# A selective scan on one core: half of each step's update made on TensorE in the last group, with its readouts by halves, the scan state carried in the ring, and some attention work moved to other slots

## The chip, the cores and the metric

The kernel runs on one core of one Trainium2 chip. The metric is the device time of one execution in microseconds (us), from the core's first to its last work; lower is better.

## The reference, cut to what matters

Two layers are added to `x` (32 sequences of 128 tokens by 512 channels) in turn. The first is an attention layer (16 heads, softmax, output projection plus a skip path). The second is a state-space layer on 1024 inner channels with 16 states; its core is a scan over the 128 tokens:

```python
xr, gate = jnp.split(x @ W_in.T, 2, axis=-1)
xc = silu(depthwise_conv(xr + t_emb)); xn = layernorm(xc)
Bm, Cm, dt = jnp.split(xn @ W_xproj.T, 3, axis=-1)
Ad = 1.0 + (tanh(dt @ W_dt.T + b_dt) * 0.01) * -tanh(A_log)
Bd = Bm * jnp.minimum(norm(xn), 1.0)
def step(h, inputs):                       # h: (batch, 16 states, 1024 channels)
    ad, bd, xt, ct = inputs
    h = jnp.clip(h * ad[:, :, None] + bd[:, :, None] * xt[:, None, :], -10.0, 10.0)
    return h, jnp.einsum('bd,bdh->bh', ct, h)
y = ys + D * xn
return y * silu(gate) @ W_out.T
```

The clip makes the scan sequential: 128 steps for each sequence, all in fp32.

## The kernel before

**Scan layout.** Eight sequences (a group, `GB = 8`) times 16 states fill the 128 partitions; the free axis holds the 1024 channels. There are four groups of 128 steps. A block is 16 steps (`BT`), so there are 32 blocks (`NJ`). Steps are scaled by the running product of the decays (`cum`), so that one step is one VectorE instruction, a saturating add of 128x1024 (`TENSOR_ADD_SAT`, L638, in the trace `CUSTOM_DVE_ANT_0`): new state = clamp(old state + update). States go round a ring of `RING = 6` entries. The update of a step is the token's row of `xn` broadcast over the 16 states by a DMA of 512 KB into one of four buffers `xb` (`x_rows`, L279), then scaled in place by the step coefficient on ScalarE (`update`, L451). TensorE reads four states at a time (`quad`, L945): for each half of 512 channels four matmuls against block-diagonal `c_bd`, in four column tiles of the array, accumulate `y` in the PSUM tile `py`. At the start of each block but a group's first VectorE copies and rescales the carried state (L625), and `cum` begins again at 1.

**Pipeline.** One software pipeline of 44 iterations (`ITERS`) of 16 slots; each engine runs its own list in program order and semaphores tie the lists together. In iteration `i` layer norm is at sequence `i`, attention at `i-1`, the inner layer (projection, convolution, norm) at `i-2`, coefficients at `i-3`, the block's derived coefficients at block `i-10` (slots 13 and 14), the scan at block `i-11`, the gated output at block `i-12`. So iterations 0 to 10 have no scan, 11 to 32 have everything, and from about 34 on only scan and output are left; the last group, blocks 24 to 31, is scanned in iterations 35 to 42.

**PSUM.** The six banks `pa`, `pi`, `ps0` to `ps3` are each handed from use to use in a fixed order (`BANKS`); a user waits until the one before has been copied out (`begin`, `emptied`). `p0` to `p3` are the transposed attention weights in `ps0` to `ps3`; `c0`, `c1` (transposed convolution output) follow `p2`, `p3` in `ps2`, `ps3`; `pv` follows `p0`.

```python
def x_rows(step):
    ...
    sp.wait_ge(s_h, max(step - XBUF + 1, 0))
    ...
    sp.dma_start(xb[buf][:], src).then_inc(s_xb[buf], 16)
```

## Time and profile before

| | |
|---|---|
| time, median of 3 runs | 2145.52 us (2142.11 to 2145.95) |
| time of the profiled execution | 2142.95 us |
| its span, first to last instruction | 2141.2 us |
| busy in the span: TensorE / VectorE / ScalarE / GpSimd | 1879.6 / 1673.1 / 1165.8 / 566.6 us |
| granted TensorE clock, mean | 0.961 of full |

The span is cut into stages by the pipeline: set-up and the iterations without scan (to about 442 us), 22 iterations with everything, two that run out, and eight iterations of scan and output alone (about 1801 to 2118 us), then one last output. Busy shares differ much between these stages, so they are read stage by stage. PE is TensorE, DVE VectorE, ACT ScalarE, POOL GpSimd, SP the engine that issues all DMAs. Every fp32 matmul stands in the trace as two records.

### The profile page before, as it was taken

The page shows a single profiled execution, that of the slowest core. Times are in us where ns is not written, and L with a number is a line of the kernel's source. Part 1 is how long each engine was busy: PE and PEld are TensorE (multiplying, and loading weights), DVE is VectorE, ACT ScalarE, POOL GpSimd, SP SyncE. Part 2 cuts the span into 40 slices and gives each one's busy share as a digit, 9 for nine tenths or more (in the row PEclk, how much of TensorE's full clock was granted, in tenths as well). Part 3 has the DMA queues.
Part 4 walks back from the last instruction along what each step waited for, and adds up shares of the span by engine and source line. Part 5 has one row for each costly group of instructions (what it writes and reads, how often), then busy time and mean ns, then how long its engine had stood idle before and what let it go on. Part 6 is the DMA issues. An engine that isn't in the chain of part 4 may idle for free.

```text
span 2141.2 us, 37910 instructions
## 1 busy us (share of the span) xinstructions
PE 1879.6 (88%) x14340; PEld 1284.2 (60%) x14340; DVE 1673.1 (78%) x2843; ACT 1165.8 (54%) x2448; POOL 566.6 (26%) x486
## 2 busy tenths in 40 slices
PE   5888888799999999999999999999999976776676
PEld 4786778676667666666666666666666642222222
DVE  3556655689888888889988888888888887777774
ACT  4334333466655556666666655555666654555543
POOL 1122121223333232223233333333223222122121
PEclk9999999999999999999999999999999997888888
DMA  7020011167677766667776767676676778999995
GB/s 281 21 60 32 31 48 44 43 182 197 186 196 198 195 183 186 185 193 203 190 196 185 196 189 198 196 189 188 184 187 192 196 194 226 248 243 232 239 239 143
DMA packets 128165, 370.08 MB, mean 173 GB/s; under 512 B 27360, under 2 KB 28384, under 8 KB 127088
## 3 DMA queue, kind: packets, MB, share of 16 engines
q1 hardware_dynamic: 127984, 367.66, 62.8%
q8 instruction: 115, 1.88, 0.4%
q14 instruction: 66, 0.54, 0.1%
HBM read 333.26 MB, written 34.34 MB: 172 GB/s over the span
## 4 chain that ended last, share of the span: by engine, by line
PE 54%; issue 18%; DVE 14%; ACT 8%; POOL 3%; DMA 2%; SPq 0%; POOLq 0%; DVEq 0%; ACTq 0%
PE pi L841 18%; PE pa L841 10%; PE pa L972 8%; DVE ring L638 5%; PE pa L848 5%; PE ps L834 5%; DVE xc L713 4%; PE py L945 4%; ACT xc L495 2%; ACT prob L476 2%; PE ps L866 2%; PE ps L889 2%; DVE x_t L682 1%; PE ps L921 1%; POOL zb L400 1%
## 5 line engine op out<-in xcount | busy, mean ns | idle before, releaser
L638 DVE CUSTOM_DVE_ANT_0 ring<-ring,xb,top 128x1024 f32<-128x1024 f32 x512 | 734.4, 1434 | 53.7 <-ACT xb L451 42.7
L451 ACT ACTIVATE xb<-xb,bq 128x1024 f32<-128x1024 f32 x512 | 583.8, 1145 | 210.2 <-DMA xb<-xn_d 207.9
L945 PE MATMUL py<-ring,c_bd 128*32 128x512 f32 x2048 | 277.6, 664 | 126.6 <-DVE ring L638 126.5
L367 POOL TENSOR_TENSOR prob<-prob,rinv 128x512 f32<-128x512 f32 x128 | 134.1, 1050 | 587.8 <-DVE rinv L675 587.8
L713 DVE SCALAR_TENSOR_TENSOR xc<-xr,cvec,xc 128x128 f32<-128x128 f32 x768 | 261.7, 409 | 0.6 <-ACT xc L495 0.5
L841 PEld LDWEIGHTS pi<-xn_t,w 128*128 128x128 f32 x2048 | 244.5, 198 | 13.5 <-issue 10.3
L841 PE MATMUL pi<-xn_t,w 128*128 128x128 f32 x2048 | 247.3, 281 | 2.6 <-DVE x_t L698 2.6
L972 PE MATMUL pa<-w_out,z_t 128*128 128x512 f32 x512 | 239.4, 614 | 0.3 <-ACT z_t L455 0.3
L945 PEld LDWEIGHTS py<-ring,c_bd 128*32 128x32 f32 x2048 | 57.6, 115 | 266.4 <-issue 174.6
L476 ACT ACTIVATE prob<-ps,nmax 128x128 f32<-128x128 f32 x512 | 177.3, 356 | 6.4 <-DVE nmax L670 6.4
L972 PEld LDWEIGHTS pa<-w_out,z_t 128*128 128x128 f32 x512 | 95.4, 195 | 122.4 <-issue 122.4
L495 ACT ACTIVATE xc<-xr,cvec 128x128 f32<-128x128 f32 x256 | 105.1, 482 | 87.1 <-DVE xr L706 87.1
L407 POOL TENSOR_TENSOR zb<-zb,gate 128x512 f32<-128x512 f32 x64 | 123.7, 1940 | 76.6 <-DVE zb L763 76.6
L374 POOL TENSOR_SCALAR rstd<-mv 128x1 f32<-128x1 f32 x32 | 40.0, 1251 | 372.5 <-DVE mv L726 372.5
L841 PE MATMUL pa<-xn_t,w 128*128 128x128 f32 x1024 | 122.6, 279 | 8.2 <-ACT xn_t L455 8.1
L841 PEld LDWEIGHTS pi<-q_t,w 128*128 128x128 f32 x1024 | 118.5, 192 | 13.2 <-issue 10.0
L841 PEld LDWEIGHTS pa<-xn_t,w 128*128 128x128 f32 x1024 | 118.7, 194 | 10.0 <-ACT xn_t L455 10.0
L841 PE MATMUL pi<-x_t,w_in 128*128 128x128 f32 x1024 | 122.8, 278 | 0.0
L841 PE MATMUL pi<-q_t,w 128*128 128x128 f32 x1024 | 120.6, 276 | 0.8 <-DVE q_t L661 0.8
L848 PE MATMUL pi<-w_in,x1o_t 128*128 128x512 f32 x256 | 119.2, 609 | 1.8 <-DVE xr L706 1.8
L841 PE MATMUL pa<-x_t,w_in 128*128 128x128 f32 x1024 | 119.7, 275 | 0.0
L841 PEld LDWEIGHTS pi<-x_t,w_in 128*128 128x128 f32 x1024 | 116.7, 192 | 4.6 <-issue 0.8
(131 smaller groups left out, 2680.8 us busy)
## 6 DMA issues: line engine op xcount, KB each, us to landing
xb<-xn_d SPq DMA_DIRECT2D x512, 512.0 KB, 5.0
xn_d<-xn_tok SPq DMA_DIRECT2D x128, 128.0 KB
zb<-xn_d SPq DMA_DIRECT2D x32, 512.0 KB, 5.1
x_tok<-in_x SPq DMA_DIRECT2D x32, 256.0 KB, 2.7
s_res<-in_cond SPq DMA_DIRECT2D x32, 256.0 KB, 3.4
s_res<-in_x_t SPq DMA_DIRECT2D x32, 256.0 KB, 6.7
x_d<-thg SPq DMA_DIRECT2D x128, 64.0 KB
x_o<-x_d SPq DMA_DIRECT2D x32, 256.0 KB, 4.5
```

The costliest lines, as they stand in the source:

```text
L367: nc.gpsimd.tensor_tensor(prob[:, j], prob[:, j], rinv[:, 4 * j:4 * j + 4, None].to_broadcast([P, 4, T]), ALU.mult).then_inc(s_pr, 1)
L407: nc.gpsimd.tensor_tensor(zb[:, r], zb[:, r], gate[:, r], ALU.mult).then_inc(s_z, 1)
L451: nc.scalar.activation(xb[buf][:], xb[buf][:], ACT.Copy, scale=bq[e % 2][:, s:s + 1]).then_inc(s_u, 1)
L476: last = nc.scalar.activation(prob[:, j, m, :], chunks(bank[f"ps{j}"][:])[:, m, :], ACT.Exp, bias=nmax[:, col:col + 1], accum_out=rsum[:, ...
L495: last = nc.scalar.activation(xc[:, c, :], xr[:, c, 3:3 + T], ACT.Identity, bias=cvec[:, c, 4:5], scale=cvec[:, c, 3:4])
L638: nc.vector._custom_dve(bass.dve_ops.TENSOR_ADD_SAT, out=ring[:, entry(j, s), :], in0=ring[:, entry(j, s - 1), :], in1=xb[step % XBUF][:], ...
L713: nc.vector.scalar_tensor_tensor(out=xc[:, c, :], in0=xr[:, c, k:k + T], scalar=cvec[:, c, k:k + 1], in1=xc[:, c, :], op0=ALU.mult, op1=AL ...
L834: last = nc.tensor.transpose(bank[BANK[name]][:, P * j:P * j + P], src(j), ident[:])
L841: last = nc.tensor.matmul(bank[BANK[name]][:, P * m:P * m + P], weights[:, k, col + P * m:col + P * m + P], src[:, k, :], start=(k == 0), ...
L848: last = nc.tensor.matmul(bank[BANK[name]][:], src[:, k, :], weights[:, k, col:col + H], start=(k == 0), stop=(k == HM - 1))
L945: last = nc.tensor.matmul(py[32 * col:32 * col + 32, H * half:H * half + H], c_bd[j % 2][:, s, :], ring[:, entry(j, s), H * half:H * half ...
L972: last = nc.tensor.matmul(bank["pa"][:], z_t[:, k, :], w_out[:, k, :], start=(k == 0), stop=(k == CM - 1))
```

## The change

**The last group.** In iterations 35 to 42 (`i >= TAIL`) each step is made in two halves of 512 channels (`half_scan`). The first half is as before at half size: 256 KB broadcast by DMA into one of eight half buffers, scaled by ScalarE (`half_update` of ScalarE). For the second half TensorE makes the update: `half_update` of TensorE multiplies a transposed block-diagonal of the step coefficients (`b_t`, 32 rows for each of four steps) by a block of 128 rows of `xn` (`x_half`, one DMA of 256 KB a block), four steps at once on four row tiles of 32 rows, into `ps0` to `ps3`; VectorE takes it from PSUM. The block-diagonal is made on GpSimd (`blocks`, into `b_bd`), transposed on TensorE (`turn_b`), and copied by ScalarE. Readouts are made by halves (`half_quad`), and the other TensorE work of the block is cut into parts between them (`tail`). `z0`, `z1` move to bank `pa`, `x1oT`, `g0`, `g1`, `bT` to `pi`.

**Everywhere.** The ring has one extra entry per group instead of per block: the copy and rescaling of the carried state (L625, 28 times) is gone, `cum` runs on over a whole group, and only a memset is left at a group's start. The copies of `p2` and `p3` move from slot 12 to slot 11; `xnT` moves from slot 15 to 14 on TensorE; ScalarE does attention work ahead of the inner layer's in a slot. In iterations 0 to 10 the fourth softmax part moves two slots up and the copy of `v` goes right before it.

```diff
+LAST = NJ - GB
+TAIL = LAST + L_SCAN
+BANKS_TAIL = {
+    "pa": [("z0", L_OUT), ("z1", L_OUT), ("out", L_OUT)],
+    "pi": [("x1oT", L_SCAN), ("g0", L_SCAN), ("g1", L_SCAN), ("bT", L_DER)],
+}
 BANK = {name: bank for bank, held in BANKS.items() for name, _ in held}
...
+            def half_x_rows(step):
+
+                k = step - BT * LAST
+                if k < 2 * XBUF:
+                    sp.wait_ge(s_h, BT * LAST - XBUF + k % XBUF + 1)
+                else:
+                    sp.wait_ge(s_h0, k - 2 * XBUF + 1)
+                g, t = divmod(step, T)
+                src = xn_d[g, t // BT, t % 4, t // 4 % 4][None, :, 0:H].broadcast_to([DS, GB, H])
+                sp.dma_start(xh[k % (2 * XBUF)], src).then_inc(s_xh[k % (2 * XBUF)], 16)
+
...
-                if s == (8 if early(n + L_ATT) else 7):
-                    if n:
-                        act.wait_ge(*filled("pv", n - 1))
-                    kept("v", n, v_tok[:], bank["pa"][:])
-                if s in (5, 6, 7, 9):
-                    nm = (5, 6, 7, 9).index(s)
+                if s == 7 and not early(n + L_ATT):
+                    v_copy(n)
+                for nm in {5: (0,), 6: (1,), 7: (2, 3)}.get(s, ()) if early(n + L_ATT) else {5: (0,), 6: (1,), 7: (2,), 9: (3,)}.get(s, ()):
...
-                if s == 12:
-                    for j in (3, 1):
-                        kept(f"p{j}", n, flat(prob_t[:, j]), bank[f"ps{j}"][:])
+                if s in (11, 12):
+                    j = 3 if s == 11 else 1
+                    kept(f"p{j}", n, flat(prob_t[:, j]), bank[f"ps{j}"][:])
...
                 par = j % 2
-                if s == 0 and j:
-                    dve.wait_ge(s_h, BT * j)
-                    k = j % GB
-                    if k:
-                        nc.vector.tensor_scalar(ring[:, entry(j, -1), :], ring[:, entry(j - 1, BT - 1), :],
-                                                cum[par ^ 1][:, BT - 1:BT], cf[par][:, 2, 0:1], ALU.mult, ALU.mult).then_inc(s_keep, 1)
-                    else:
-                        nc.vector.memset(ring[:, entry(j, -1), :], 0.0).then_inc(s_keep, 1)
-                    dve.wait_ge(s_keep, j)
+                if s == 0 and j and j % GB == 0:
+                    dve.wait_ge(s_y, quads_read(j, -1))
+                    nc.vector.memset(ring[:, entry(j, -1), :], 0.0).then_inc(s_keep, 1)
+                    dve.wait_ge(s_keep, j // GB)
...
+            def half_scan(s, j):
+
+                par = j % 2
+                if s == 0 and j == LAST:
+                    dve.wait_ge(s_y, quads_read(j, -1))
+                    nc.vector.memset(ring[:, entry(j, -1), :], 0.0).then_inc(s_keep, 1)
+                    dve.wait_ge(s_keep, j // GB)
+                half = s // 2 % 2
+                cols = slice(H * half, H * half + H)
+                for st in (4 * (s // 4) + 2 * (s % 2), 4 * (s // 4) + 2 * (s % 2) + 1):
+                    step = BT * j + st
+                    k = step - BT * LAST
+                    if half == 0 and quads_read(j, st) > QUADS * LAST:
+                        dve.wait_ge(s_y0, quads_read(j, st) - QUADS * LAST)
+                    else:
+                        dve.wait_ge(s_y, quads_read(j, st))
+                    if half:
+                        dve.wait_ge(s_up, k + 1)
+                        dve.wait_ge(s_h, step)
+                        u = bank[f"ps{st % 4}"][:]
+                    else:
+                        dve.wait_ge(s_u, step + 1)
+                        dve.wait_ge(s_h0, k)
+                        u = xh[k % (2 * XBUF)]
+                    nc.vector._custom_dve(bass.dve_ops.TENSOR_ADD_SAT, out=ring[:, entry(j, st), cols], in0=ring[:, entry(j, st - 1), cols],
+                                          in1=u, s0=top[par][:, st:st + 1], s1=low[par][:, st:st + 1]).then_inc(s_h if half else s_h0, 1)
...
             def layer_norm(s, n):
-                if s == 15:
+                if s == 14:
                     pe.wait_ge(s_xn, n + 1)
                     transposes("xnT", n, lambda j: x_tok[:, P * j:P * j + P])
...
+            def half_quad(j, q, half):
+                if half == 0:
+                    if q == 0:
+                        pe.wait_ge(s_cbd, j + 1)
+                        pe.wait_ge(s_yd, j)
+                    pe.wait_ge(s_h0, BT * (j - LAST) + 4 * q + 4)
+                    read(j, q, 0).then_inc(s_y0, 1)
+                else:
+                    pe.wait_ge(s_h, BT * j + 4 * q + 4)
+                    read(j, q, 1).then_inc(s_y, 1)
+
+            def half_update(j, q):
+
+                if q == 0:
+                    pe.wait_ge(*emptied("bT", j))
+                    pe.wait_ge(s_xhalf[j % 2], 16 * ((j - LAST) // 2 + 1))
+                    if j == LAST:
+                        for name in ("proj", "p1", "coefT", "c1"):
+                            pe.wait_ge(*emptied(name, NB - 1))
+                pe.wait_ge(s_h, BT * j + 4 * q)
+                for col in range(4):
+                    h = slice(32 * col, 32 * col + 32)
+                    nc.tensor.matmul(bank[f"ps{col}"][:], b_t[j % 2][h, q, :], x_half[j % 2][h, :], start=True, stop=True).then_inc(s_up, 1)
+
+            def tail(s, i):
+
+                j, o = i - L_SCAN, i - L_OUT
+                scanned = active(i, L_SCAN)
+                if s % 4 == 0 and scanned:
+                    half_update(j, s // 4)
+                if s == 0 and o >= LAST:
+                    half_quad(o, QUADS - 1, 1)
+                elif s == 0:
+                    quad(o, QUADS - 1)
+                elif s % 4 == 0 and scanned:
+                    half_quad(j, s // 4 - 1, 1)
+                if s == 1 and scanned:
+                    pe.wait_ge(s_x1l[j % 3], 16 * (j // 3 + 1))
+                    transposes("x1oT", j, lambda m: x1_o[j % 3][:, P * m:P * m + P])
+                    pe.wait_ge(*emptied("x1oT", j))
+                    gate_part("g0", j, 0)
+                if s in (5, 6):
+                    hh = s - 5
+                    pe.wait_ge(s_z, 2 * o + hh + 1)
+                    transposes(f"z{hh}", o, lambda m: zb[:, H * hh + P * m:H * hh + P * m + P])
+                if s % 4 == 2 and scanned:
+                    half_quad(j, s // 4, 0)
+                if s == 3 and scanned:
+                    gate_part("g0", j, 1)
+                if s in (5, 7) and scanned:
+                    gate_part("g1", j, s // 2 - 2)
+                if s in (9, 11, 13, 15):
+                    out_part(o, s // 2 - 4)
+                if s == 15 and active(i, L_DER):
+                    turn_b(i - L_DER)
+
+            def turn_b(e):
+                pe.wait_ge(s_bbd, e - LAST + 1)
+                transposes("bT", e, lambda r: b_bd[:, r, :])
+
+            def gate_part(name, j, part):
+                if part == 0:
+                    begin(name, j)
+                for k in (2 * part, 2 * part + 1):
+                    last = nc.tensor.matmul(bank[home(name, j)][:], x1o_t[:, k, :], w_in[:, k, CI + H * int(name[1]):CI + H * int(name[1]) + H],
+                                            start=(k == 0), stop=(k == HM - 1))
```

In the rows below stand line, operation, tile written <- tiles read, size, and the semaphores waited for.

**VectorE, block 30 (iteration 41), slots 4 to 10, before:** `xb0` to `xb3` are the scaled updates, `gate` the output gate.

```order
L638 ISA ring<-ring,xb0,top0,low0 128x1024 [waits step_done,update_ready,y_quad_in_psum]
L638 ISA ring<-ring,xb1,top0,low0 128x1024 [waits step_done,update_ready]
L638 ISA ring<-ring,xb2,top0,low0 128x1024 [waits step_done,update_ready,y_quad_in_psum]
L638 ISA ring<-ring,xb3,top0,low0 128x1024 [waits step_done,update_ready,y_quad_in_psum]
L638 ISA ring<-ring,xb0,top0,low0 128x1024 [waits step_done,update_ready,y_quad_in_psum]
L756 SCALAR_TENSOR_TENSOR gate<-thg,pi 128x512 [waits z_ready,tanh_gate_ready]
L638 ISA ring<-ring,xb1,top0,low0 128x1024 [waits step_done,update_ready,y_quad_in_psum]
L638 ISA ring<-ring,xb2,top0,low0 128x1024 [waits step_done,update_ready,y_quad_in_psum]
L756 SCALAR_TENSOR_TENSOR gate<-thg,pa 128x512 [waits z_ready,tanh_gate_ready]
```

And after, slots 4 to 7, one quad (the updates in `ps0` to `ps3` are TensorE's):

```order
L750 ISA ring<-ring,xb0,top0,low0 128x512 [waits step_done_in_first_half,update_ready,y_quad_of_first_half_in_psum]
L750 ISA ring<-ring,xb1,top0,low0 128x512 [waits step_done_in_first_half,update_ready,y_quad_of_first_half_in_psum]
L750 ISA ring<-ring,xb2,top0,low0 128x512 [waits step_done_in_first_half,update_ready,y_quad_of_first_half_in_psum]
L750 ISA ring<-ring,xb3,top0,low0 128x512 [waits step_done_in_first_half,update_ready,y_quad_of_first_half_in_psum]
L750 ISA ring<-ring,ps0,top0,low0 128x512 [waits step_done,half_update_in_psum,y_quad_in_psum]
L750 ISA ring<-ring,ps1,top0,low0 128x512 [waits step_done,half_update_in_psum,y_quad_in_psum]
L875 SCALAR_TENSOR_TENSOR gate<-thg,pi 128x512 [waits z_ready,tanh_gate_ready]
L750 ISA ring<-ring,ps2,top0,low0 128x512 [waits step_done,half_update_in_psum,y_quad_in_psum]
L750 ISA ring<-ring,ps3,top0,low0 128x512 [waits step_done,half_update_in_psum,y_quad_in_psum]
```

Each 128x1024 step has become two of 128x512, four of the first half, then four of the second; the first gate operation stands between the second pair of second halves.

**TensorE, block 30, slots 4 to 9, before:** `py` is the readout, `pi` then `pa` the two halves of the gate projection, `x1_o` the residual.

```order
L945 MATMUL py<-ring,c_bd0 32x512 [waits step_done,y_plus_d_xn_ready,c_blockdiag_ready]
L945 MATMUL py<-ring,c_bd0 32x512 x7
L848 MATMUL pi<-w_in,x1o_t 128x512 [waits pi_free,ps2_free]
L848 MATMUL pi<-w_in,x1o_t 128x512 x3
L945 MATMUL py<-ring,c_bd0 32x512 [waits step_done]
L945 MATMUL py<-ring,c_bd0 32x512 x7
L834 MATMUL ps2<-ident,zb 128x128 [waits ps2_free,z_ready]
L834 MATMUL ps2<-ident,zb 128x128 x3
L834 MATMUL ps3<-ident,zb 128x128 [waits ps3_free]
L834 MATMUL ps3<-ident,zb 128x128 x3
L848 MATMUL pa<-w_in,x1o_t 128x512 [waits pa_free]
L848 MATMUL pa<-w_in,x1o_t 128x512 x3
```

And after, slots 4 to 6 (`b_t` lies in the memory of `prob`, `x_half` in that of `prob_t`):

```order
L1096 MATMUL ps0<-prob_t,prob 128x512 [waits step_done]
L1096 MATMUL ps1<-prob_t,prob 128x512
L1096 MATMUL ps2<-prob_t,prob 128x512
L1096 MATMUL ps3<-prob_t,prob 128x512
L1062 MATMUL py<-ring,c_bd0 32x512 [waits step_done]
L1062 MATMUL py<-ring,c_bd0 32x512 x3
L956 MATMUL pa<-ident,zb 128x128 [waits pa_free,z_ready]
L956 MATMUL pa<-ident,zb 128x128 x3
L1138 MATMUL pi<-w_in,x1o_t 128x512 [waits pi_free]
L1138 MATMUL pi<-w_in,x1o_t 128x512
L956 MATMUL pa<-ident,zb 128x128 [waits pa_free,z_ready]
```

The four row-tile matmuls and a half readout stand at the head of each quad, the other half readout in its middle; the second gate projection now goes to `pi` and waits for its release.

**ScalarE, an iteration without scan, slots 7 and 8, the copy of `v`, before:**

```order
L476 ACTIVATE prob,rsum<-ps0,nmax 128x128 [waits ps0_full,neg_max_ready]
L476 ACTIVATE prob,rsum<-ps0,nmax 128x128 x3
L495 ACTIVATE xc<-xr,cvec 128x128 [waits pi_free]
L495 ACTIVATE xc<-xr,cvec 128x128 x3
L502 ACTIVATE th<-xc 128x512 [waits silu_ready,conv_step_done]
L455 ACTIVATE v_tok<-pa 128x512 [waits pa_full,ps0_full]
L476 ACTIVATE prob,rsum<-ps1,nmax 128x128 [waits ps1_full,neg_max_ready]
L476 ACTIVATE prob,rsum<-ps1,nmax 128x128 x3
```

After:

```order
L561 ACTIVATE prob,rsum<-ps0,nmax 128x128 [waits ps0_full,neg_max_ready]
L561 ACTIVATE prob,rsum<-ps0,nmax 128x128 x3
L536 ACTIVATE v_tok<-pa 128x512 [waits pa_full,ps0_full]
L561 ACTIVATE prob,rsum<-ps1,nmax 128x128 [waits ps1_full,neg_max_ready]
L561 ACTIVATE prob,rsum<-ps1,nmax 128x128 x3
L580 ACTIVATE xc<-xr,cvec 128x128 [waits pi_free]
L580 ACTIVATE xc<-xr,cvec 128x128 x3
L587 ACTIVATE th<-xc 128x512 [waits silu_ready,conv_step_done]
```

The copy of `v` and the fourth softmax part (from `ps1`) now stand ahead of the convolution (`xc`) and `th` instead of behind them.

## Rows read from the trace of the kernel before

**Rows 1.** Busy time by stretch: engine us (count), granted clock, DMA share, GB/s.

```profile
236.00:278.00 42.00, 35.16 (x341) 31.89 (x340) 25.17 (x60) 16.22 (x55) 8.78 (x11) 0.96 0.13 40
1420.00:1478.00 58.00, 55.98 (x446) 38.86 (x445) 50.69 (x88) 35.35 (x77) 17.64 (x15) 1.00 0.71 192
1801.00:2118.00 317.00, 223.11 (x871) 79.03 (x870) 234.79 (x218) 166.37 (x169) 74.14 (x33) 0.85 0.96 239
```

**Rows 2.** GpSimd in time: start, us, what; two block-diagonals, blocks 24 and 31.

```profile
1420.97 2.35 POOL L400 TENSOR_TENSOR zb<-zb,rows 128x1024 f32<-128x1024 f32 x1
...
1800.96 2.08 POOL L390 TENSOR_TENSOR c_bd<-cq,mask 128x512 f32<-128x512 f32 x1 [25.30 <-DVE bq L654]
...
2078.26 1.05 POOL L390 TENSOR_TENSOR c_bd<-cq,mask 128x512 f32<-128x512 f32 x1 [22.63 <-DVE bq L654]
```

**Rows 3.** Groups of lines, 1801 to 2118 us: busy, mean ns, idle before.

```profile
L451 ACT ACTIVATE xb<-xb,bq 128x1024 f32<-128x1024 f32 x129 | 147.9, 1149 | 150.3 <-DMA xb<-xn_d 150.3
...
L638 DVE CUSTOM_DVE_ANT_0 ring<-ring,xb,top 128x1024 f32<-128x1024 f32 x129 | 200.3, 1553 | 45.8 <-ACT xb L451 36.5 <-DVE ring L638 6.9 <-issue 0.7
```

**Rows 4.** Groups of lines on VectorE, 600 to 1700 us.

```profile
L718 DVE SCALAR_TENSOR_TENSOR xc<-th,xc 128x512 f32<-128x512 f32 x38 | 26.9, 708 | 21.1 <-ACT th L502 21.1
...
L739 DVE SCALAR_TENSOR_TENSOR xn_tok<-xn_tok,rstd,rows 128x1024 f32<-128x1024 f32 x19 | 24.3, 1279 | 0.0
```

**Rows 5.** VectorE in time in the last group.

```profile
1885.80 1.34 DVE L638 CUSTOM_DVE_ANT_0 ring<-ring,xb,top 128x1024 f32<-128x1024 f32 x1
1887.31 1.35 DVE L638 CUSTOM_DVE_ANT_0 ring<-ring,xb,top 128x1024 f32<-128x1024 f32 x1 [0.17 <-DVE ring L638]
1888.57 1.22 DVE L763 TENSOR_TENSOR zb<-py,zb 128x1024 f32<-128x1024 f32 x1
...
1917.09 0.18 DVE L646 TENSOR_TENSOR_SCAN cum<-cf,ones 128x15 f32<-128x15 f32 x1
...
1917.97 2.15 DVE L638 CUSTOM_DVE_ANT_0 ring<-ring,xb,top 128x1024 f32<-128x1024 f32 x1
```

**Rows 6.** VectorE in time beside the first operation of rows 2.

```profile
1422.12 0.69 DVE L766 SCALAR_TENSOR_TENSOR x_o<-pa,x_o 128x512 f32<-128x512 f32 x1 [2.81 <-PE pa L972]
```

**Rows 7.** TensorE in time in the last group, 1892 to 1901 us.

```profile
1893.39 3.64 PE L945 MATMUL py<-ring,c_bd 128*32 128x512 f32 x16 [6.39 <-DVE ring L638]
1896.96 3.70 PE L848 MATMUL pi<-w_in,x1o_t 128*128 128x512 f32 x8
```

**Rows 8.** TensorE in time, an iteration with everything, 1439 to 1444 us.

```profile
1439.77 1.92 PE L945 MATMUL py<-ring,c_bd 128*32 128x512 f32 x16
1441.63 1.17 PE L866 MATMUL ps<-k_t,q_t 32*128 32x128 f32 x32
1442.73 1.49 PE L841 MATMUL pi<-x_t,w_in 128*128 128x128 f32 x11
```

**Rows 9.** TensorE in time, an iteration with everything, 1463 to 1474 us.

```profile
1469.79 1.06 PE L834 MATMUL ps<-ident,xc 128*128 128x128 f32 x8 [1.66 <-DVE prob_t L689]
1470.78 1.08 PE L889 MATMUL ps<-prob_t,v_tok 128*32 128x128 f32 x32
```

**Rows 10.** VectorE in time beside rows 9.

```profile
1467.70 1.34 DVE L638 CUSTOM_DVE_ANT_0 ring<-ring,xb,top 128x1024 f32<-128x1024 f32 x1
1468.95 1.28 DVE L689 COPY prob_t<-ps 128x512 f32<-128x512 f32 x2
```

**Rows 11.** Waits of TensorE in total, 32 to 450 us: us, times, longest.

```profile
PE ps L834 <- ACT v_tok L455: 44.6, 10, 6.1
...
PE pa L841 <- ACT xn_t L455: 8.1, 10, 2.6
```

**Rows 12.** ScalarE in time, an iteration without scan.

```profile
255.42 1.63 ACT L495 ACTIVATE xc<-xr,cvec 128x128 f32<-128x128 f32 x4
256.96 0.61 ACT L502 ACTIVATE th<-xc 128x512 f32<-128x512 f32 x1
257.48 0.57 ACT L455 ACTIVATE v_tok<-pa 128x512 f32<-128x512 f32 x1
257.96 0.34 ACT L476 ACTIVATE prob<-ps,nmax 128x128 f32<-128x128 f32 x1
```

**Rows 13.** The end: VectorE in time, from the last scan step.

```profile
2119.04 1.34 DVE L638 CUSTOM_DVE_ANT_0 ring<-ring,xb,top 128x1024 f32<-128x1024 f32 x1 [0.95 <-ACT xb L451]
...
2124.14 1.22 DVE L763 TENSOR_TENSOR zb<-py,zb 128x1024 f32<-128x1024 f32 x1 [1.19 <-PE py L945]
```

215 lines of the change are left out of this document (150 added, 65 removed).

## The prediction, made blind

> **What bounds the kernel now.** I cut the span into stages first, because a mean over it mixes different limits [rows 1]. With everything running (1420 to 1478 us) TensorE is busy 56 of 58 us at full clock and the DMAs are at 0.71: TensorE is the bound. Without scan (236 to 278 us) it is busy 35 of 42 us, so waits cost. In the last group (1801 to 2118 us) TensorE is busy 223 of 317 us, VectorE 235, ScalarE 166, but the DMA share is 0.96 at 239 GB/s: the loads are the bound. The block-diagonal made once an iteration dates the last group [rows 2]: from block 24's to block 31's (2078.26 - 1800.96) / 7 = 39.6 us each. Who waits confirms it [rows 3]: ScalarE's scaling idles 150.3 us for the broadcasts, VectorE's steps idle 36.5 us for ScalarE, and 129 steps of 1.553 us keep VectorE busy 200 us.
>
> **The last group, loads.** An iteration carries 16 x 512 KB of broadcasts, and some 1.3 MB of other loads and stores. The broadcasts halve, one block load of 256 KB is added: 9.3 MB become 5.4 MB. Even at the measured 239 GB/s that is 22.6 us, against 39.6 now, so the loads stop being the bound. With eight half buffers a load may start a quad and a half of steps before it is used. ScalarE scales 512 instead of 1024 columns and has room either way.
>
> **The last group, VectorE.** No row shows a step of 512 columns. From 1024 to 512 columns another three-operand operation falls from 1.279 to 0.708 us, its contended cases included [rows 4], so about 0.59 us goes; a step of 1.34 us becomes 0.75. What counts is start to start: 1.51 us where a step follows the step it depends on (1885.80, 1887.31), 1.26 where another operation follows it (1887.31, 1888.57) [rows 5], hence 0.92 and 0.67. A quad is now four dependent first halves and four dependent second halves, with the change of half independent: 6 x 0.92 + 2 x 0.67 = 6.86 us, four of them 27.4. An operation of another kind adds its duration less the overlap of 0.08: `zb` 1.14, the second gate operation and `x_o` 0.6 each, the first gate operation 0.35, since it fills a dependence gap; the derived coefficients add 0.88 (1917.09 to 1917.97) [rows 5, 6]. Sum 31.0 us. The gap of 0.17 us is now paid 24 times on half the work, so halves are dearer per column; were the fixed part smaller or larger by 0.06 us, the iteration moves by 2 us.
>
> Contention nearly goes. A step beside GpSimd takes 2.15 instead of 1.34 us [rows 5], and the mean of 1.553 says 0.21 us a step [rows 3]. With one input from PSUM nothing is added: `x_o<-pa` takes 0.69 us wholly inside GpSimd's 2.35 us operation [rows 6, 2]. After the change GpSimd's work falls where VectorE does second halves, which read PSUM: I charge nothing, and 2 us an iteration if that cover is gone.
>
> **The last group, TensorE.** A matmul of 512 columns takes 0.86 us (four in 3.70 with the last one's tail of some 0.2, hence 3.45) [rows 7]; the gate and output projections are 16, 13.8 us. A half readout is 0.93 us (eight matmuls in 1.86, start to start) [rows 8]; eight make 7.4. Transposes, eight in 0.99 start to start [rows 9]: x1oT 0.5, z 1.0, and now bT 0.5. The new updates, four matmuls on row tiles, have no row at 512 columns. Sixteen on row tiles at 128 columns take 1.10 us, 0.28 for four [rows 8], which is four at once; as one pass of columns they would take the half readout's 0.93, one after another 3.45. I take 0.93, the bound that the nearest kind gives: 3.7 us an iteration. Sum 26.9 us.
>
> Each quad also changes between full array, column and row tiles three times more. The readout in rows 8 is 1.86 us against 16 x 0.43 / 4 = 1.72 for its records, so a change costs at most 0.14, 12 of them 1.7 us: 28.6. The Trainium skill (TensorEngine Tiling (Array Packing), Key Properties) says that changing the tiling mode drains TensorE. By the rule without a figure each switch would cost a full drain; the row shows that this is small here, and the sum goes by the row.
>
> The order brings one new wait. The second gate projection now goes to `pi` and waits for the first gate operation, which stands behind two second halves of quad 1. TensorE comes to it about 2.4 us after the quad's start (update 0.93, half readout 0.93, transposes 0.5), the gate is finished at 5.8: 3.4 us idle. Behind it are queued the rest of the projection, z1, a half readout and quad 2's updates, 5.8 us in all; these updates come at 11.5, and the tanh and gate that depend on the projection at 12.0, where VectorE alone would be at 11.25. So VectorE loses 0.75: 31.8. Such a wait can also cost clock. After 6.39 us of idling the engine ran at the lower level (1.2 GHz): a readout of 3.64 instead of 1.92 us [rows 7, 8], and the stage has 0.85 of full clock [rows 1]. I add 1.7 us for one such stretch an iteration. Forecast 33.5 us; 8 x (39.6 - 33.5) = **49 us** saved. The derived chain (GpSimd 1.05, transposes 0.5, a ScalarE copy of 0.57 [rows 12], updates 0.93) runs behind two slots of second halves and quad 0's first halves, over 6 us, and is late for nobody.
>
> **Iterations with everything.** TensorE waits 1.66 us for the copies of `p2` and `p0` [rows 9]. VectorE does not idle there: a step, then both copies, end 1470.23 [rows 10], and ahead of them, without a gap, the product with tanh. Moving the copy of `p2` one slot up does not shorten this list, and `pv` still needs that of `p0`. So `c0`, `c1` start at once, but `pv` waits until 1470.3 instead of starting at 1470.78: 0.5 us, not 1.66. L625 goes (0.8 us, 21 times here), where VectorE is not late for TensorE. 22 x 0.5 = **11 us**.
>
> **Iterations without scan.** TensorE waits 4.5 us an iteration for the copy of `v` and 0.8 for `xn_t` [rows 11]. The copy of `v` comes 2.1 us earlier (convolution and tanh no longer ahead of it), but these and VectorE's product come about 1.9 later, behind that copy and the fourth softmax part of 4 x 0.34 [rows 12], and the `vT` scaling, for which the next projection waits, stands behind that product. The wait mostly moves. `xnT` one slot earlier does remove the 0.8. I take 0.6 us each, **6 us**, between 14 saved and 8 lost.
>
> **The end.** After the last step, which ends at 2119.04 + 1.34 = 2120.38, `zb` starts at 2124.14 [rows 13], behind an output projection and a whole readout. After the change only a half readout and `x_o` stand between: **3 us**. The two run-out iterations lose L625: **1 us**.
>
> Sum 49 + 11 + 6 + 3 + 1 = 70. Against the profiled execution's 2142.95 us this gives **2073 us**. That execution is 2.6 us below the median, inside the runs shown.
>
> **The rivals.**
> *TensorE becomes the bound (20%).* If the waits keep the clock at 0.85, 28.6 us of work take 33.6, and with the idle 3.4 an iteration is 37.0: 21 us saved, 2101. For it speaks the new wait in each iteration; against it that TensorE, now busy some 85% of the time, had 0.96 of full clock in the stage with 84% [rows 1]. The Trainium skill (TensorE: Matmul & The Clock Gate, HAM oscillation) says that a wait between short groups of matmuls throttles the engine anew in every round. By this rule the result would be the one of this rival.
> *The wait for the copies vanishes whole (8%).* If VectorE has slack that the list hides, 1.66 x 22 = 36 instead of 11: 2048. Rows 10 speak against it.
> *The moved slots give nothing and cost in the early stage (8%).* 0 for 11 and 8 lost for 6 saved: 2098.
> *The row tiles run one after another (4%), slower than before.* Updates of 3.45 us add 10.1 to 28.6; at a clock of 0.85 that is 45.5 us, with the wait 48.9: 74 lost, 21 saved elsewhere, 2196. It decides from an iteration of 39.6 + 21 / 8 = 42.2 us on. The rows show the small row tiles running together, [rows 8], hence the low chance.
>
> **How the numbers follow.** The forecast has 60%; its own range, 31.8 to 35.5 us an iteration and the bounds of the two other stages, is 2055 to 2092. With the two rivals near 2100 and part of the one at 2048 the range is 2050 to 2104. A measurement of this kernel tells about 0.2% (4 us) from no change. All cases but the last are faster: 95% faster, 1% same, 4% slower.
>
> **What would show it.** Right: about 33 us between block-diagonals in the last group; half steps of 0.75 to 0.8 us with 0.17 gaps and the same length from PSUM; four updates in about 0.9 us; a DMA share near 0.6; one wait of TensorE of some 3 us for the gate; in the full iterations the wait of 1.66 replaced by one of about 1.2 ahead of `pv`, the period half a us shorter. Wrong: updates of 3 us, a granted clock still at 0.85, VectorE idling for the updates or for the coefficients' load, early iterations longer than before.

## The result, and the profile after

The changed kernel takes 2119.98 us (median of 4 runs, 2115.46 to 2122.55) against 2143.82 us (4 runs, 2141.89 to 2145.95): a ratio of 0.9888, 95% interval 0.9873 to 0.9904. It is faster by 24 us, where 70 were forecast, and lies above the range. Its profiled execution has a span of 2117.3 us (before 2141.2) at a mean granted clock of 0.971 (0.961).

Busy time by stretch of the changed kernel, the columns of [rows 1]; the first row is the last group, the two others the stretches of [rows 1] with everything and without scan:

```profile
1793.00:2110.00 317.00, 268.82 (x1203) 89.48 (x1200) 239.98 (x343) 112.83 (x181) 61.92 (x43) 0.93 0.45 142
1420.00:1478.00 58.00, 56.41 (x447) 39.03 (x446) 50.85 (x86) 35.84 (x77) 18.00 (x17) 1.00 0.71 194
236.00:278.00 42.00, 36.21 (x327) 32.34 (x327) 24.96 (x60) 16.24 (x55) 7.51 (x11) 0.88 0.10 30
```

The loads have stopped being the bound: the DMA share fell from 0.96 to 0.45, TensorE's clock rose from 0.85 to 0.93. The surprise is in the third row, 0.88 where [rows 1] had 0.96.

The stages show where the time is. They are cut at the starts of the block-diagonals on GpSimd, as in [rows 2]; block 31's now stands here:

```profile
1798.91 2.03 POOL L450 TENSOR_TENSOR c_bd<-cq,mask 128x512 f32<-128x512 f32 x1
...
2057.80 1.05 POOL L450 TENSOR_TENSOR c_bd<-cq,mask 128x512 f32<-128x512 f32 x1
```

| us | to block 0's | blocks 0 to 22 | 22 to 24 | 24 to 25 | 25 to 31 (each) | from 31 to the end |
|---|---|---|---|---|---|---|
| before | 442.3 | 1268.1 | 90.5 | 39.8 | 237.5 (39.58) | 62.9 |
| after | 448.3 | 1259.3 | 91.3 | 45.4 | 213.5 (35.58) | 59.5 |
| after less before | +6.0 | -8.8 | +0.8 | +5.6 | -24.0 | -3.4 |
| forecast | -6 | -11 | -1 | -6.1 | -36.6 | -9.1 |

The last column holds block 31's scan as well as the end. The last row sums to the forecast 70, the row above it to the 23.9 us between the spans.

**One iteration of the last group.** TensorE in time (start, us, what, idle before):

```profile
1918.87 1.14 PE L1096 MATMUL ps<-prob_t,prob 32*128 32x512 f32 x8 [0.69 <-ACT prob L536]
1919.94 1.07 PE L1062 MATMUL py<-ring,c_bd 128*32 128x512 f32 x8
1920.94 0.66 PE L956 MATMUL pi<-ident,x_o 128*128 128x128 f32 x4
1922.37 1.96 PE L1138 MATMUL pi<-w_in,x1o_t 128*128 128x512 f32 x4 [0.78 <-ACT x1o_t L536]
...
1932.91 3.44 PE L1138 MATMUL pi<-w_in,x1o_t 128*128 128x512 f32 x4 [3.02 <-DVE gate L875]
1936.18 0.60 PE L956 MATMUL pa<-ident,zb 128*128 128x128 f32 x4
1936.71 1.07 PE L1062 MATMUL py<-ring,c_bd 128*32 128x512 f32 x8
1937.71 1.99 PE L1138 MATMUL pi<-w_in,x1o_t 128*128 128x512 f32 x4
```

The four updates together take 1.07 us from start to start: the row tiles run at once. A half readout takes 1.00 (1936.71 to 1937.71). The gate wait that was forecast at 3.4 is 3.02 us, and the first projection part behind it takes 3.44 instead of 1.96, at the lower clock level.

VectorE in time beside it:

```profile
1929.75 0.81 DVE L750 CUSTOM_DVE_ANT_0 ring<-ring,xb,top 128x512 f32<-128x512 f32 x1 [0.17 <-DVE ring L750]
1930.48 0.80 DVE L750 CUSTOM_DVE_ANT_0 ring<-ring,ps,top 128x512 f32<-128x512 f32 x1
1931.45 0.81 DVE L750 CUSTOM_DVE_ANT_0 ring<-ring,ps,top 128x512 f32<-128x512 f32 x1 [0.17 <-DVE ring L750]
1932.17 0.68 DVE L875 SCALAR_TENSOR_TENSOR gate<-thg,pi 128x512 f32<-128x512 f32 x1
...
1937.85 0.81 DVE L750 CUSTOM_DVE_ANT_0 ring<-ring,xb,top 128x512 f32<-128x512 f32 x1 [1.60 <-PE py L1062]
1938.82 0.81 DVE L750 CUSTOM_DVE_ANT_0 ring<-ring,xb,top 128x512 f32<-128x512 f32 x1 [0.17 <-DVE ring L750]
1940.36 0.69 DVE L875 SCALAR_TENSOR_TENSOR gate<-thg,pi 128x512 f32<-128x512 f32 x1 [0.72 <-ACT thg L623]
```

A half step takes 0.81 us, from SBUF and from PSUM alike, and stands 0.97 us apart from one that it depends on, 0.73 from one that it doesn't (1929.75, 1930.48). TensorE's delay comes back to VectorE as 1.60 us for a half readout, as 0.72 for tanh, and as 0.71 more (at 1953.51) for `x_o`, which waits for the output projection.

The iterations after the switch are of two kinds, by clock (windows from one block-diagonal to the next, columns as above):

```profile
1844.35:1878.61 34.26, 29.78 (x145) 9.77 (x144) 28.95 (x43) 13.57 (x23) 6.88 (x6) 1.00 0.51 162
1878.61:1914.52 35.91, 31.43 (x145) 10.19 (x144) 28.97 (x43) 13.58 (x23) 6.90 (x7) 0.95 0.48 155
```

One of them ran at full clock and took 34.26 us, the others 35.7 to 35.9 at 0.95. Experiments 1, 3 and 7, which keep the gate wait, have seven more at full clock, 34.27 to 34.28 us each, beside others at 0.95 and 35.7 to 35.9. So the clock costs 1.6 us an iteration (35.84, the mean of the five, less 34.26). The iteration at full clock shows what is left without it:

```profile
1847.61 0.69 DVE L885 SCALAR_TENSOR_TENSOR x_o<-pa,x_o 128x512 f32<-128x512 f32 x1 [0.71 <-PE pa L1150]
...
1868.73 0.69 DVE L875 SCALAR_TENSOR_TENSOR gate<-thg,pi 128x512 f32<-128x512 f32 x1 [0.70 <-ACT thg L623]
```

VectorE waits for the output projection and for tanh as in the other iterations, but the wait of 1.60 us for a half readout isn't there: it belongs to the lower clock. The DMA share is near 0.5, where 0.6 was forecast.

**The switch into the last group** (its first iteration), TensorE, then ScalarE:

```profile
1799.94 0.60 PE L956 MATMUL pi<-ident,prob 128*128 128x128 f32 x4
1807.80 2.09 PE L1096 MATMUL ps<-prob_t,prob 32*128 32x512 f32 x8 [7.26 <-ACT prob L536]
1809.82 3.47 PE L1062 MATMUL py<-ring,c_bd 128*32 128x512 f32 x16
```

```profile
1803.21 0.72 ACT L532 ACTIVATE xb<-xb,bq 128x512 f32<-128x512 f32 x1 [1.79 <-DMA xb<-xn_d]
1806.54 0.72 ACT L532 ACTIVATE xb<-xb,bq 128x512 f32<-128x512 f32 x1 [2.61 <-DMA xb<-xn_d]
1807.17 0.58 ACT L536 ACTIVATE prob<-pi 128x512 f32<-128x512 f32 x1
```

and VectorE's second half step:

```profile
1813.37 0.81 DVE L750 CUSTOM_DVE_ANT_0 ring<-ring,xb,top 128x512 f32<-128x512 f32 x1 [8.60 <-PE py L1062]
```

ScalarE takes its list in order. Ahead of the copy of the transposed `b` stand scalings whose loads could start only when the last full-width buffers came free, so the copy comes at 1807.17 and TensorE idles 7.26 us for it. Behind that wait is queued the last readout of the block before, which VectorE's second half step needs: it stands still for 8.60 us (1804.77 to 1813.37).

**Iterations with everything**, TensorE's waits in total, 470 to 1720 us:

```profile
PE ps L1011 <- DVE prob_t L807: 27.2, 22, 1.2
```

The wait of 1.66 us [rows 9] is now 1.2 ahead of `pv`, as forecast.

**Iterations without scan**, TensorE's waits in total, 32 to 446 us, as [rows 11]:

```profile
PE pi L963 <- DVE xn_t L778: 24.3, 10, 3.3
PE ps L956 <- ACT v_tok L536: 23.3, 10, 2.6
```

The one wait of 44.6 us in total has become two, of 23.3 for the copy of `v` and 24.3 for the `vT` scaling (`xn_t` at L778), which is new. And the work behind them runs slower. TensorE in time, first before, then after (the 32 matmuls are the projection `u`):

```profile
258.11 0.77 PE L834 MATMUL ps<-ident,v_tok 128*128 128x128 f32 x4 [4.61 <-ACT v_tok L455]
258.67 1.91 PE L834 MATMUL ps<-ident,prob 128*128 128x128 f32 x8
260.37 4.49 PE L841 MATMUL pi<-xn_t,w 128*128 128x128 f32 x32
```

```profile
303.05 0.66 PE L956 MATMUL ps<-ident,v_tok 128*128 128x128 f32 x4 [2.56 <-ACT v_tok L536]
303.54 1.18 PE L956 MATMUL ps<-ident,prob 128*128 128x128 f32 x8
307.86 5.38 PE L963 MATMUL pi<-xn_t,w 128*128 128x128 f32 x32 [3.14 <-DVE xn_t L778]
```

From TensorE's coming to the wait to the end of `u`: 4.61 + 6.75 = 11.36 us before, 2.56 + 10.19 = 12.75 after.

### The profile page after: what moved, and what is told of

Read it like the earlier page. It is cut to its first block, busy times and chain, and to the rows that moved or that the text cites. A ratio compares the mean times of both kernels' runs of the same rounds, so it can differ in the third digit from the quotient of the medians.

```text
span 2117.3 us, 38711 instructions
## 1 busy us (share of the span) xinstructions
PE 1928.0 (91%) x14628; PEld 1295.9 (61%) x14628; DVE 1671.2 (79%) x2915; ACT 1112.3 (53%) x2456; POOL 558.4 (26%) x494
## 3 DMA queue, kind: packets, MB, share of 16 engines
q8 instruction: 117, 1.92, 0.4%
## 4 chain that ended last, share of the span: by engine, by line
PE 60%; DVE 20%; ACT 9%; issue 7%; DMA 2%; SPq 0%; POOL 0%; DVEq 0%; ACTq 0%; POOLq 0%
PE pi L963 18%; PE pa L1150 10%; PE pa L963 10%; DVE ring L723 6%; PE py L1062 5%; PE pa L970 5%; DVE xc L831 4%; DVE ring L750 3%; ACT prob L561 3%; ACT xc L580 2%; PE ps L956 2%; DMA xb<-xn_d 2%; PE pi L1138 2%; PE ps L1011 2%; PE ps L988 2%
## 5 line engine op out<-in xcount | busy, mean ns | idle before, releaser
L723 DVE CUSTOM_DVE_ANT_0 ring<-ring,xb,top 128x1024 f32<-128x1024 f32 x384 | 543.4, 1415 | 8.4 <-ACT xb L524 6.8
L524 ACT ACTIVATE xb<-xb,bq 128x1024 f32<-128x1024 f32 x384 | 437.2, 1145 | 86.4 <-DMA xb<-xn_d 85.3
L1062 PE MATMUL py<-ring,c_bd 128*32 128x512 f32 x2048 | 261.4, 618 | 30.5 <-DVE ring L723 29.7
L963 PE MATMUL pi<-xn_t,w 128*128 128x128 f32 x2048 | 255.4, 286 | 27.5 <-DVE xn_t L778 24.3
L963 PEld LDWEIGHTS pi<-xn_t,w 128*128 128x128 f32 x2048 | 249.9, 202 | 42.8 <-DVE xn_t L778 28.0
L1062 PEld LDWEIGHTS py<-ring,c_bd 128*32 128x32 f32 x2048 | 51.2, 110 | 166.0 <-issue 134.1
L750 DVE CUSTOM_DVE_ANT_0 ring<-ring,xb,top 128x512 f32<-128x512 f32 x128 | 103.8, 811 | 35.3 <-PE py L1062 20.7
L480 POOL TENSOR_TENSOR zb<-zb,gate 128x512 f32<-128x512 f32 x64 | 107.9, 1694 | 75.5 <-DVE zb L882 75.5
L603 ACT ACTIVATE xc<-xn_tok 128x1024 f32<-128x1024 f32 x32 | 33.8, 1057 | 175.3 <-DVE xn_tok L857 175.3
```

What stands on the lines that cost most here:

```text
L480: nc.gpsimd.tensor_tensor(zb[:, r], zb[:, r], gate[:, r], ALU.mult).then_inc(s_z, 1)
L524: nc.scalar.activation(xb[buf][:], xb[buf][:], ACT.Copy, scale=bq[e % 2][:, s:s + 1]).then_inc(s_u, 1)
L723: nc.vector._custom_dve(bass.dve_ops.TENSOR_ADD_SAT, out=ring[:, entry(j, s), :], in0=ring[:, entry(j, s - 1), :], in1=xb[step % XBUF][:], ...
L750: nc.vector._custom_dve(bass.dve_ops.TENSOR_ADD_SAT, out=ring[:, entry(j, st), cols], in0=ring[:, entry(j, st - 1), cols], in1=u, s0=top[p ...
L963: last = nc.tensor.matmul(bank[BANK[name]][:, P * m:P * m + P], weights[:, k, col + P * m:col + P * m + P], src[:, k, :], start=(k == 0), ...
L1062: last = nc.tensor.matmul(py[32 * col:32 * col + 32, H * half:H * half + H], c_bd[j % 2][:, s, :], ring[:, entry(j, s), H * half:H * half ...
```

## The experiments

All kernels below start from the changed one. Ratios are to the kernel before, in runs on the same chip.

**1. The old order of the iterations without scan.**

```diff
-                at = (6, 7, 8, 9) if early(n + L_ATT) else (6, 7, 8, 10)
+                at = (6, 7, 8, 10)
-                for nm in {5: (0,), 6: (1,), 7: (2, 3)}.get(s, ()) if early(n + L_ATT) else {5: (0,), 6: (1,), 7: (2,), 9: (3,)}.get(s, ()):
+                for nm in {5: (0,), 6: (1,), 7: (2,), 9: (3,)}.get(s, ()):
```

(The first pair stands on GpSimd and on VectorE.) The copy of `v` is back in slot 8, behind the inner layer's work.

> The changed kernel with one part undone: in the iterations without scan the fourth softmax part, the copy of v and its place against the convolution stand where they stood before; xnT's slot and the copies of p stay as changed. The changed kernel took 2117 us here, its first block-diagonal comes at 448.3 us (442.3 before). Theory 1 (the copy of v moved forward split one wait of TensorE of 4.5 us an iteration into two of 2.3 and 2.4, which keep the clock lower: 0.88 instead of 0.96 in the same 42 us): the stage shortens by 6 us or, with the 0.8 us of xnT's slot, by up to 14; first block-diagonal at 434 to 442, total 2103 to 2111. Rival (xnT's slot or the copies of p lengthen the stage): it stays at 448, total 2117.

Measured: 2103.07 us, ratio 0.9797 (0.9771 to 0.9823); block 0's block-diagonal at 432.0 us instead of 448.3, the other stages within some 3 us. TensorE's wait for `v` is back at 40.6 us in total, the one for the `vT` scaling gone. Theory 1 in the time: the new order costs 16 us. That the split wait is the whole reason does not hold (experiment 12). What is left of the change in this stage gains 10 against before (442.3): `xnT` one slot earlier above all, since with the copies of `p` back as well (experiment 9) it is still 9.5.

**2. The first gate operation two slots earlier.**

```diff
-                at = (6, 9) if j >= LAST else (8, 10)
+                at = (4, 9) if j >= LAST else (8, 10)
```

> The changed kernel with the first gate operation of VectorE in the last group at slot 4 instead of 6, so that TensorE finds the bank free. Theory 1 (an iteration of 35.7 us is a loop of 15.1 us on VectorE up to that gate operation and 20.6 us on TensorE from there, of which 1.4 are the half clock after its 3.0 us of waiting): wait and half clock go, VectorE's list of 32.9 us binds, 33 to 34 us an iteration, total about 2100. Rival (TensorE's own 30 us of work, its clock and the other waits bind): 35 us or more an iteration, total 2112 or more.

Measured: 2095.67 us, ratio 0.976 (0.9735 to 0.9785); 32.73 us an iteration instead of 35.58, the same in all six, and 41.2 instead of 45.4 for the first. One iteration, columns as above:

```profile
1875.66:1908.40 32.74, 29.68 (x145) 9.77 (x144) 28.84 (x43) 13.72 (x23) 6.90 (x7) 1.00 0.55 168
```

Full clock, TensorE waits only for VectorE's steps and a copy, and VectorE's only gaps are the 0.17 us ahead of dependent half steps. So 32.74 us is VectorE's list by itself. Theory 1. Of the 3.1 us between this and most iterations of the changed kernel, 1.6 is clock (35.84 - 34.26) and 1.5 the delay behind the wait (34.26 - 32.74): the operations for `x_o` and for the second gate now start 0.72 to 0.73 us after the half step before them, where they started 1.51 to 1.52 after it.

**3. In slot 0 the last readout of the block before ahead of the updates.**

```diff
-                if s % 4 == 0 and scanned:
-                    half_update(j, s // 4)
                 if s == 0 and o >= LAST:
                     half_quad(o, QUADS - 1, 1)
                 elif s == 0:
                     quad(o, QUADS - 1)
-                elif s % 4 == 0 and scanned:
+                if s % 4 == 0 and scanned:
+                    half_update(j, s // 4)
+                if s in (4, 8, 12) and scanned:
                     half_quad(j, s // 4 - 1, 1)
```

> The changed kernel with TensorE reading out the last quad of the block before ahead of the first update of a block, instead of behind it. Theory 1 (the update waits for the transposed coefficients: 0.7 us an iteration and 7.3 us at the switch, where the readout and through it VectorE, 8.6 us, are held up): the first iteration of the last group falls from 45.4 to about 38, the others by 0.7, total about 2105. Rival (VectorE is then held up by the load and the update instead): the switch keeps its 45 us, total 2113 or more.

Measured: 2111.99 us, ratio 0.9839 (0.9816 to 0.9861); the first iteration of the last group takes 38.2 us instead of 45.4, the six others 35.34 instead of 35.58. Theory 1 for the switch: most of its loss was the order of two pieces in TensorE's queue. The 0.7 us that it gave each of the others did not come: they take 34.3 or 35.7 to 35.9 us as in the changed kernel, and two instead of one ran at full clock.

**4. The change without its last-group part.**

```diff
-LAST = NJ - GB
+LAST = NJ
```

(with it the two conditions at the switch are made false). The last group is scanned by whole steps again.

> The changed kernel without the halves: the last group is scanned like the others, all else as changed (ring without the carried copy, copies of p, xnT, the softmax order). Theory 1 (from the two traces: early stage +6, 22 iterations -0.4 each, last group alone -24 less 6 at the switch): about 2140 us, the last group's iterations 39 us. Rival (the carried copy that went shortens the load-bound iterations too): 0.8 us each, 38.8, total about 2134.

Measured: 2138.34 us, ratio 0.996 (0.9944 to 0.9977); 447.8 us to block 0, 1260.3 for the full iterations, 39.07 an iteration of the last group. So the rest of the change gains 8 us in the full iterations, loses 5.5 in the early stage; the last-group part is worth 15 us by the ratios (0.9960 less 0.9888 of 2144), 20 by the stages (338.8 - 318.4 from block 24 to the end); the two agree within the intervals of the ratios. The theories, 39 and 38.8 us an iteration, are too close to be told apart: single iterations before lie between 38.0 and 41.5.

**5. The three edits of 1 to 3 together.**

> The changed kernel with all three single edits together: the old order of the copy of v and the softmax parts in the iterations without scan, the first gate operation at slot 4 of the last group, and in slot 0 the last readout of the block before ahead of the updates. Theory A (the three costs stand in different places: one in the early stage, one in the loop through both engines, one in the first iteration of the last group): first block-diagonal near 432 us, the switch 36 to 38 us, 32.7 us an iteration after it, end near 55 us; span 2064 to 2078 us, and the median some 40 us below the changed kernel. Rival B (the two edits in the last group remove the same idling of TensorE): the last group gains no more than with the gate edit alone, the switch stays at 41 us, span near 2080 us. Rival C (the early gain was luck of one profile): the first block-diagonal is again near 448 us.

Measured: 2075.13 us (2071.92 to 2076.68), ratio 0.9672 (0.9652 to 0.9693): stages 430.9, 1260.8, 91.1, 38.4, 32.75 an iteration, 57.1; span 2074.8. Theory A, with the switch 0.4 and the end 2 us longer than it had them. By the spans the edits alone gain 20.8, 22.1 and 7.7 us, together 42.5: edits 2 and 3 share the switch, which they shorten by 4.2 and 7.2 us alone and by 7.0 together, and the 3.1 and 1.4 us by which the later iterations of experiments 1 and 3 had been shorter, by more of them at full clock, are part of what edit 2 gives anyway.

**6. Matmuls without use in TensorE's early waits.**

```diff
+                if s in (8, 10) and early(n + L_ATT):
+                    for _ in range(2):
+                        nc.tensor.matmul(py[:, 0:H], ident[:], w5[:, 0, 0, :], start=True, stop=True)
```

> The changed kernel, and in the iterations without scan two more matmuls of 512 columns ahead of each of TensorE's two waits, in slots 8 and 10, with their result in a PSUM bank that nobody reads there. They are 3.4 us of added work an iteration at full clock, and the two waits that they stand in are 4.4 us together. Theory A (the early stage lost because one long wait was cut into two short ones and the granted clock fell, 0.88 against 0.96): the granted clock of 236 to 278 us rises to 0.94 or more and the first block-diagonal comes earlier than the 448 us of the changed kernel, at 436 to 444 us, although work was added. Rival B (the clock has nothing to do with it; the order itself lengthens the chain between the engines): the clock stays near 0.88 or rises without effect, and the first block-diagonal comes at 448 us or later, up to 8 us later. The later stages are unchanged in both.

Measured: 2103.5 us, ratio 0.9806 (0.9784 to 0.9828), 16 us below the changed kernel by the medians and 13 by the spans, with 3.4 us more work in each iteration without scan. The block-diagonal of block 0 comes at 434.6 us, the granted clock of 236 to 278 us is 1.00, and `u` has its full speed:

```profile
295.29 0.66 PE L956 MATMUL ps<-ident,v_tok 128*128 128x128 f32 x4 [0.84 <-ACT v_tok L536]
295.79 1.04 PE L956 MATMUL ps<-ident,prob 128*128 128x128 f32 x8
296.66 1.88 PE L996 MATMUL py<-w,ident 128*128 128x512 f32 x4
300.11 3.84 PE L963 MATMUL pi<-xn_t,w 128*128 128x128 f32 x32 [1.57 <-DVE xn_t L778]
```

Theory A: the clock is a cost of its own here. The Trainium skill (TensorE: Matmul & The Clock Gate, A second HAM failure mode: psum-queue depth-cycling) says that frequent short idling between groups of matmuls makes the clock swing. The trace agrees: no wait of this stage is longer than 3.3 us after the change, where waits reached 6.1 before [rows 11], and the clock from 236 to 278 us is lower, 0.88 against 0.96.

**7. The copies of `p3` and `p2` back in slot 12.**

```diff
-                if s in (11, 12):
-                    j = 3 if s == 11 else 1
-                    kept(f"p{j}", n, flat(prob_t[:, j]), bank[f"ps{j}"][:])
+                if s == 12:
+                    for j in (3, 1):
+                        kept(f"p{j}", n, flat(prob_t[:, j]), bank[f"ps{j}"][:])
```

(and the same for `p2`, `p0` on VectorE.)

> The changed kernel with the copies of the attention outputs p3 and p2 back in slot 12, so that all four copies stand there as in the kernel before; nothing else is altered. Theory A (the prediction's step: the product with tanh and the two copies are one list on VectorE, so the move gave c0 and c1 an early start and 0.4 to 0.5 us an iteration): the 22 iterations with everything take 1266 to 1269 us again instead of 1259, and TensorE's wait of 1.66 us comes back in the place of 1.2. Rival B (the gain of those iterations comes from the step that no longer clears the ring in each iteration, 0.8 us on VectorE): they stay at 1259 to 1261 us.

Measured: 2121.64 us, ratio 0.9895 (0.9871 to 0.9919); the full iterations take 1268.8 us again, and TensorE's wait there is

```profile
PE ps L955 <- DVE prob_t L806: 36.5, 22, 1.7
```

Theory A: the gain of the full iterations is the moved copy alone, 9.5 / 22 = 0.43 us each; leaving out the ring's copy (L625) gave nothing there. Neither theory has that block 0's block-diagonal comes at 439.9 us, 8 earlier. There the wait for `prob_t` grew from 1.03 to 1.64 us and the iteration got shorter, 40.9 us in most, where the changed kernel has 42.0 to 43.4 in all but one (40.46, with the same pattern as here):

```profile
298.94 1.11 PE L955 MATMUL ps<-ident,v_tok 128*128 128x128 f32 x4 [2.56 <-ACT v_tok L536]
299.85 1.92 PE L955 MATMUL ps<-ident,prob 128*128 128x128 f32 x8
303.76 3.50 PE L962 MATMUL pi<-xn_t,w 128*128 128x128 f32 x29 [2.00 <-DVE xn_t L778]
```

The same two waits stand here, but the slow stretch lies on the short transposes ahead of the second wait (1.92 us, which the wait absorbs: 2.00 instead of 3.14), and `u` runs at full speed. A slow stretch that a wait absorbs is free; one on the 32 matmuls of `u` costs 1.5 to 2.7 us (5.38 and, an iteration later, 6.51, against 3.84).

**8. The three edits together, with the matmuls of 6.**

> The kernel with all three edits together, with the same added matmuls in slots 8 and 10 of the iterations without scan. With the old order TensorE waits once, for 4 us, behind slot 8, and the added matmuls of slot 10 stand behind that wait. Theory A (the clock is what the early stage lost, and the old order has it back already): nothing is left to gain, the work of slot 10 is added to the path, and the first block-diagonal comes 5 to 15 us later than without the added matmuls. Rival B (even the old order loses clock): it comes earlier than without them, below 430 us. The later stages as without them.

Measured: 2077.83 us, ratio 0.9688 (0.9666 to 0.9711), block 0's block-diagonal at 437.7 us. Theory A: 6.8 us later than without them; with the old order there is too little clock to win back.

**9. The three edits, and the copies back in slot 12 in the iterations without scan alone.**

> The kernel with all three edits together, and in the iterations without scan alone also the copies of p3 and p2 back in slot 12; in the others they stay in slot 11. Theory A (with the old order TensorE's one long wait keeps the clock at 0.96 already, and the moved copies shorten the wait for prob_t): the first block-diagonal comes 3 to 9 us later than the 431 us of the three edits alone, since nine waits of 1.0 us grow to 1.7. Rival B (the moved copies cost clock there in both orders, as the run with all copies back suggests, 439.9 against 448.3 us): it comes earlier, at 423 to 428 us. Later stages unchanged in both.

Measured: 2076.66 us, ratio 0.9687 (0.9667 to 0.9708), block 0's block-diagonal at 432.8 us against 430.9. Neither theory's number: 1.9 us later, within what executions of one early stage differ by (447.8 to 451.1 us in the four with the new order). The effect of experiment 7 needs the new order; that the moved copies cost clock in both is refuted.

**10. Edits 2 and 3 with the new early order, and one matmul in each wait instead of two.**

> The changed kernel with the gate operation at slot 4 and the last readout ahead of the updates, the new order of the iterations without scan kept, and one more matmul of 512 columns ahead of each of TensorE's waits in slots 8 and 10 there, in the place of two. Theory A (the clock is what the new order lost; one matmul is enough to hold it, and it stands wholly inside the waits): granted clock of 236 to 278 us 0.97 or more, first block-diagonal at 428 to 434 us, span 2070 to 2078 us, as good as the old order. Rival B (one is too little): clock below 0.93 and the first block-diagonal near 445 us.

Measured: 2078.06 us, ratio 0.9691 (0.9672 to 0.9709), block 0's block-diagonal at 438.3 us, clock 1.00 from 236 to 278 us. Neither: of eight iterations five stay at full clock, with 40.4 to 40.7 us, and three fall to 0.96 and take 42.0 to 42.3. One matmul holds the clock only some of the time.

**11. Experiment 5 with `z1` of the last block in bank `pi`.**

```diff
+    if name == "z1" and n == NJ - 1:
+        return "pi"
     return BANK_TAIL[name] if n + LAG[name] >= TAIL else BANK[name]
```

(and the order of the banks' uses in that iteration.)

> The kernel with all three edits together, and in the very last iteration z1 in bank pi instead of behind z0 in pa. In the changed kernel 19.4 us lie between the start of the last addition into zb and the end of the span, against 17.1 before (17.06 = 2141.2 - 2124.14); z0 and z1 share one bank there, so TensorE waits 0.78 and 0.69 us for their copies and the last projection starts later. Theory A (the shared bank is that loss): one of the two waits goes, and this stretch becomes 1.0 to 2.5 us shorter than the 18 us of the three edits. Rival B (GpSimd's product and the lower clock set it): it is shortened by less than 0.5 us. All other stages unchanged; the median cannot tell either from the three edits alone.

The end of the changed kernel, then that of this one:

```profile
2100.48 1.12 PE L956 MATMUL pa<-ident,zb 128*128 128x128 f32 x4 [2.69 <-POOL zb L480]
2102.38 1.09 PE L956 MATMUL pa<-ident,zb 128*128 128x128 f32 x4 [0.78 <-ACT z_t L536]
2104.15 10.00 PE L1150 MATMUL pa<-w_out,z_t 128*128 128x512 f32 x16 [0.69 <-ACT z_t L536]
```

```profile
2055.19 0.66 PE L959 MATMUL pa<-ident,zb 128*128 128x128 f32 x4 [2.69 <-POOL zb L483]
2056.41 1.12 PE L959 MATMUL pi<-ident,zb 128*128 128x128 f32 x4 [0.56 <-POOL zb L483]
2057.32 8.27 PE L1153 MATMUL pa<-w_out,z_t 128*128 128x512 f32 x16
```

Measured: 2072.08 us (2069.32 to 2079.5), ratio 0.9673 (0.9642 to 0.9705). From the start of the last addition into `zb` to the end it is 16.2 us, against 19.7 in experiment 5 and 18.1 in experiment 2: against experiment 2 the bank gives 1.8, within theory A. Experiment 5, for which 18 us was written down, has 19.7 in its own profile, and most of the rest of the difference is clock (its projection takes 10.16 us, that of experiment 2 8.57, this one 8.27). The median can't be told from that of experiment 5. These two have the lowest medians measured, some 46 us below the changed kernel; experiments 8 to 10 and 12 lie within 6 us of them.

**12. Edits 2 and 3, and early only the copy of `v`.**

```diff
-                for nm in {5: (0,), 6: (1,), 7: (2, 3)}.get(s, ()) if early(n + L_ATT) else {5: (0,), 6: (1,), 7: (2,), 9: (3,)}.get(s, ()):
+                for nm in {5: (0,), 6: (1,), 7: (2,), 9: (3,)}.get(s, ()):
...
+                if s == 7 and early(n + L_ATT):
+                    v_copy(n)
```

(and the rescaling of the fourth part back in slot 10.)

> The changed kernel with the gate operation at slot 4 and the last readout ahead of the updates, and in the iterations without scan only the copy of v early (right behind the third softmax part); the fourth softmax part, the rescaling of its row sums and the product with them stay where the kernel before had them. At equal clock the changed kernel's iterations without scan take 40.5 us (clock 1.00) or 42.3 (0.96), the kernel with the old order there 39.3 or 40.7. Theory A (the early fourth softmax part puts the convolution, tanh and VectorE's product ahead of the vT scaling late, and that is the 1.2 us): without it these iterations take 39 to 40.7 us, the first block-diagonal comes at 425 to 436 us. Rival B (the early copy of v itself costs, as it cuts the wait in two): they still take 42 us and more, the first block-diagonal comes at 444 to 450 us. The last group as with the gate and readout edits, 32.7 us an iteration.

Measured: 2076.14 us, ratio 0.9683 (0.9663 to 0.9703), block 0's block-diagonal at 436.0 us. Iterations without scan, one at full clock, one typical:

```profile
90.51:129.91 39.40, 33.80 (x337) 30.08 (x337) 26.34 (x62) 16.30 (x55) 8.81 (x11) 1.00 0.13 41
253.36:294.20 40.84, 36.31 (x337) 32.62 (x337) 25.74 (x60) 16.23 (x58) 8.81 (x11) 0.92 0.13 40
```

At full clock the 39.4 us of the old order (39.3 in experiment 1) are back, against 40.5 with the fourth softmax part early (experiments 6 and 10, whose added matmuls stand inside the waits; no iteration of the new order ran at full clock without them). The wait for the `vT` scaling falls from 24.3 to 10.4 us in total. So that part is the 1.2 us: theory A. But the clock is 0.92 in the others, where the old order has 0.92 to 0.96, mostly 0.94 and more, although TensorE waits less in total (the waits for `v`, `vT` and `prob_t` are 42.9 us to 430 us, against 49.9 for `v` and `prob_t` in experiment 1). Yet block 0's block-diagonal comes 4 us later than there (436.0 against 432.0): what the early copy of `v` takes off the waits is lost again, at the lower clock.

## Why the prediction was wrong

What bounds each stage, and what takes its place, was right; the sum failed in the terms below. Of the 46 us that are missing, 24.3 lie in the first seven iterations of the last group (12 of them in its first), 12 in the iterations without scan, 5.7 from block 31 on, and 4 in the two other stages.

**The last group: 42.7 us forecast for its first seven iterations, 18.4 measured.** Forecast 33.5 us an iteration = list 31.0 + coupling 0.75 + clock 1.7. Measured 35.8 = 32.74 + 1.5 + 1.6 (experiment 2 and the iterations at full clock).
- *The list.* The half step was taken as 0.75 us with spacings of 0.92 and 0.67; it is 0.81 with 0.975 and 0.73. By 24 and 8 of them that is 29.2 instead of 27.4 us, and this 1.8 is the whole miss of the list. The working had named this lever (0.06 us a half step moves the iteration by 2). The 0.59 us taken off for half the columns came from another operation [rows 4]; the step lost 0.53 (1.34 to 0.81). The rows held a pair that gives 0.53, `zb` with 1.22 us for 1024 columns [rows 5] and `x_o` with 0.69 for 512 [rows 6].
- *The coupling.* "VectorE loses 0.75" is the step whose structure was wrong. The delay behind the gate wait was followed once round, to tanh, and there VectorE does idle 0.70 us. But TensorE carries the delay on to the end of the block, and there it comes back a second time: `x_o` waits 0.71 us for the output projection. Together 1.5, in every iteration at full clock. TensorE can't make the delay good, since its own work is longer than forecast: 29.7 us busy at full clock instead of 28.6 (updates 1.07 for 0.93, half readouts 1.00 for 0.93, a pair of projection matmuls 1.9 from start to start, 1922.37 to 1924.26, for 1.72). Whether these are the changes of tiling, taken at 0.14 us at most, is not shown: each of the four matmuls of an update also raises a semaphore, and no run separates the two.
- *Clock.* 1.7 forecast, 1.6 measured; it reaches VectorE as the 1.60 us for a half readout. Right, as were the gate wait (3.4, measured 3.02), the concurrent row tiles and the absence of contention on PSUM operands (none of the 128 half steps from PSUM took more than 0.81 us). The loads were 5.6 MB an iteration (155 GB/s in 35.91 us) for 5.4, on which nothing hangs.
- *The switch.* 33.5 us was taken for the first iteration too; it took 45.4. The prediction said that the derived chain "is late for nobody"; it looked at GpSimd, TensorE and the copy's own length, not at the loads that stand ahead of that copy in ScalarE's queue in the one iteration in which full-width buffers are still in use. Experiment 3 gives 7.2 of the 12 us back, experiments 10 and 11, with the gate operation moved too (35.4, 35.7), nearly all.

**Iterations without scan, 6 forecast, 6 lost.** The step "the wait mostly moves", with 0.6 us gained each, was right about the wait, and the `xnT` slot did gain (8.1 us of waits became 2.2). But it took the later `vT` scaling for a wait that only moves, and the clock for unchanged. With the early fourth softmax part the scaling comes so late that the iteration is 1.2 us longer (experiment 12), and the clock takes some 0.6 more, since with two waits instead of one the slow stretch falls on `u` (experiments 6 and 7). The mean iteration is 42.4 us, in experiment 1 it is 40.6; 9 x 1.8 = 16 us, what experiment 1 gives back. A loss of 6 lay inside the bound of 8 that the prediction gave this stage.

**From block 31 on, 9.1 forecast, 3.4 measured.** The last block's scan gained 4.6 us (42.1 to 37.5, from its block-diagonal to the end of its last step) where 6.1 was forecast, for the reasons above. The shorter readout came (last half step to `zb` 2097.86 - 2095.32 = 2.5 us for 3.8 [rows 13]), but gave 1.2 instead of 3. And the stretch from `zb` to the end, priced at no change, grew from 17.1 to 19.4: the bank that `z0` and `z1` now share is 1.8 of it (experiment 11 against 2), the clock 1.4 (the last projection takes 10.00 us, in experiment 2 8.57), and 0.8 was gained otherwise.

**Full iterations, 11 forecast, 8.8 measured.** Right by mechanism and nearly by size, 0.43 us for 0.5; experiment 7 shows it. The 1 us forecast for the run-out did not show: 0.8 more instead, in a stage that differs between the runs by more than that (89.2 to 92.8 us).

**The rivals.** "TensorE becomes the bound" (2101) and "the moved slots" (2098) were the nearest, and neither is what happened. For the first, the clock was 0.95, not 0.85, and VectorE's list is the bound as soon as the gate wait is gone. Of the second, the half on the full iterations is refuted, while the other half, a loss in the early stage, came (6 of its 8 us). The wait that vanishes whole and serial row tiles are refuted. With 35.5 us an iteration and 8 us lost early at once, the rest as forecast, the sum is 2103, more than the 2092 of the forecast's own range, and with nothing gained in the full iterations 2114; both are too low: the first iteration of the last group and the stretch behind `zb` had no bound of their own.

Open is why experiments 10, 11 and 12 switch in 35.4 to 36.3 us where 5, 8 and 9 with the same order need 38.3 to 38.5; no run varies that alone. Nor was a version run that keeps the gate wait and removes only its clock; the split into 1.5 and 1.6 rests on eight iterations at full clock beside others at 0.95, in four executions, and why those eight kept the clock is open too.

## What to carry to other kernels

When two engines feed each other in every block, follow a new wait round the loop until it has closed, with the measured cost of each piece, and price the first iteration of a new regime by itself: what stands ahead in each queue comes from the old one. A wait cut in two is not a wait halved: ask what work runs at the lower clock behind each part, a short group ahead of another wait or the longest group of the iteration. And what an instruction costs at another size must come from its own kind, or from more than one other; where a list holds 32 of them, 0.06 us decides.

## What the runs showed of the hardware

- Matmuls without any use, 3.4 us an iteration, made the kernel 13 us (span) to 16 us (median) faster, by filling part of waits of 2.6 to 3.3 us: the granted clock went from 0.88 to 1.00, its upper level.
- Four matmuls of 512 columns at once on row tiles took 1.07 us from start to start, four on column tiles 1.00 us, against 0.86 for one full-array matmul of that length [rows 7]. These pieces stand between pieces of other shapes; what a change of shape costs by itself no run shows.
- Behind the same two waits a slow stretch cost nothing where it fell on short transposes that a further wait absorbs, and 1.5 to 2.7 us where it fell on 32 matmuls (experiment 7).
